# Routing and experts of the last layer in one stage, with the product down in three fp16 passes

## The diff under test

The two functions become one block. w2 is loaded with the attention's constants, and ScalarE and VectorE split it into two fp16 halves, times WSCALE. TensorE computes the products up of the first ten tiles (AHEAD) while VectorE works on the routing, and VectorE multiplies them between the steps of its chain; a ring of twelve tiles (RING) holds the results. Then each step of the loop, now unrolled in the program, has the products up of tile t and the transposes and product down of tile t - 10. The transposed tile is split into fp16 halves by ScalarE (high) and VectorE (low), and the product down is three fp16 passes over three chunks. The counts use the PSUM banks of the transposes and of the product down.

```diff
+        self.w2 = sb("e1_w2", [P, E1 * F1 // P * D])
...
+                      (self.w2[:, :], a["e1_w2"])]
...
-def route1(nc, NT, CAP, logits, consts, tgate, share):
+def experts1(nc, NT, CAP, logits, consts, tgate, yT, w1, w3, k1, ident, X, out):
+    AHEAD = 10
+    RING = AHEAD + 2
+    ISCALE = 16.0
+    W = E1 * F1
+    WC = W // P
...
+        w2 = [sb(f"w2_{h}", [P, WC * D], F16) for h in ("hi", "lo")]
+        first = sb("first", [P, 2, W])
+        inter = sb("inter", [P, RING, W])
+        iT = [sb(f"iT_{h}", [P, 2, W], F16) for h in ("hi", "lo")]
...
+        rank, total = turn, down
...
+        @block.tensor
+        def _(pe):
+            trio = [(c, i, j) for c in range(DC) for i, j in ((0, 0), (0, 1), (1, 0))]
+            def up_product(bank, t, w):
+                for q, (c, i, j) in enumerate(trio):
+                    m = pe.matmul(bank[:, 0:W], yT[i][:, c, t * P:(t + 1) * P], w[j][:, c * W:(c + 1) * W],
+                                  start=(q == 0), stop=(q == len(trio) - 1))
+                return m
+            def first_up(t):
+                if t >= 2:
+                    pe.wait_ge(ac_first, t - 1)
+                up_product(up1[t % 2], t, w1).then_inc(pe_up1, 1)
+            def second_up(t):
+                if t >= 2:
+                    pe.wait_ge(dv_ab, t - 1)
+                up_product(up3[t % 2], t, w3).then_inc(pe_up3, 1)
+            def counts():
+                pe.wait_ge(dv_hot, 1)
+                for n, (b0, b1) in enumerate(banks):
+                    for bank, left in ((rank[n], "before"), (total[n], "ones")):
+                        pe.matmul(bank[:, 0:(b1 - b0) * E1], consts[left][:, :], hot16[:, b0 * E1:b1 * E1], start=True,
+                                  stop=True).then_inc(pe_count, 1)
+            def turn_inter(t):
+                pe.wait_ge(dv_share, t + 1)
+                if t >= 2:
+                    pe.wait_ge(dv_iT, t - 1)
+                for c in range(WC):
+                    i = pe.transpose(turn[t % 2][:, c * P:(c + 1) * P], inter[:, t % RING, c * P:(c + 1) * P], ident[:, :])
+                i.then_inc(pe_turn, 1)
+            def product_down(t):
+                pe.wait_ge(ac_iT, t + 1)
+                pe.wait_ge(dv_iT, t + 1)
+                if t >= 2:
+                    pe.wait_ge(dv_x4, t - 1)
+                for c in range(WC):
+                    for i, j in ((0, 0), (0, 1), (1, 0)):
+                        m = pe.matmul(down[t % 2][:, 0:D], iT[i][:, t % 2, c * P:(c + 1) * P], w2[j][:, c * D:(c + 1) * D],
+                                      start=(c + i + j == 0), stop=(c == WC - 1 and i == 1))
+                m.then_inc(pe_down, 1)
+            for t in range(AHEAD):
+                if t == 5:
+                    counts()
+                first_up(t)
+                second_up(t)
+            pe.wait_ge(dv_w2, 1)
+            for t in range(AHEAD, NT + AHEAD + 1):
+                r = t - AHEAD
+                if t < NT:
+                    first_up(t)
+                if r < NT:
+                    turn_inter(r)
+                if t < NT:
+                    second_up(t)
+                if r >= 1:
+                    product_down(r - 1)
...
+            def copy_first(t):
+                act.wait_ge(pe_up1, t + 1)
+                if t >= 2:
+                    act.wait_ge(dv_ab, t - 1)
+                act.activation(first[:, t % 2, :], up1[t % 2][:, 0:W], ACT.Copy).then_inc(ac_first, 1)
+            def silu(t):
+                act.wait_ge(dv_ab, t + 1)
+                act.activation(inter[:, t % RING, :], inter[:, t % RING, :], ACT.Silu,
+                               scale=1.0 / WSCALE**2).then_inc(ac_silu, 1)
+            def high_inter(t):
+                act.wait_ge(pe_turn, t + 1)
+                if t >= 2:
+                    act.wait_ge(pe_down, t - 1)
+                act.activation(iT[0][:, t % 2, :], turn[t % 2][:, 0:W], ACT.Copy).then_inc(ac_iT, 1)
+            act.wait_ge(k1.landed, k1.LOADED)
+            act.activation(w2[0][:, :], k1.w2[:, :], ACT.Copy, scale=WSCALE).then_inc(ac_w2, 1)
+            act.wait_ge(dv_shift, 1)
+            act.activation(logits[:, :], logits[:, :], ACT.Exp).then_inc(ac_exp, 1)
+            copy_first(0)
+            for t in range(1, NT + AHEAD):
+                if t <= NT:
+                    silu(t - 1)
+                if t < NT:
+                    copy_first(t)
+                if t >= AHEAD:
+                    high_inter(t - AHEAD)
...
+            def product(t):
+                dve.wait_ge(ac_first, t + 1)
+                dve.wait_ge(pe_up3, t + 1)
+                if t >= RING:
+                    dve.wait_ge(pe_turn, t - RING + 1)
+                dve.tensor_tensor(inter[:, t % RING, :], first[:, t % 2, :], up3[t % 2][:, 0:W], ALU.mult).then_inc(dv_ab, 1)
+            def shares(t):
+                dve.wait_ge(ac_silu, t + 1)
+                i = inter[:, t % RING, :].rearrange("p (e f) -> p e f", f=F1)
+                dve.tensor_tensor(i, i, share[:, t:t + 1, :].rearrange("p o e -> p e o")
+                                  .broadcast_to([P, E1, F1]), ALU.mult).then_inc(dv_share, 1)
+            def low_inter(t):
+                dve.wait_ge(ac_iT, t + 1)
+                dve.tensor_tensor(iT[1][:, t % 2, :], turn[t % 2][:, 0:W], iT[0][:, t % 2, :], ALU.subtract).then_inc(dv_iT, 1)
+            def add_down(t):
+                dve.wait_ge(pe_down, t + 1)
+                dve.scalar_tensor_tensor(out=X[:, t, :], in0=down[t % 2][:, 0:D], scalar=1.0 / (WSCALE * ISCALE),
+                                         in1=X[:, t, :], op0=ALU.mult, op1=ALU.add).then_inc(dv_x4, 1)
+            def largest(slot):
+                chain(dve.tensor_reduce(best[:, slot, :], values, AX_X, ALU.max))
+                chain(dve.tensor_tensor(t_, values, wide(best[:, slot, :]), ALU.is_equal))
+                chain(dve.tensor_tensor(t_, t_, order, ALU.mult))
+                chain(dve.tensor_reduce(m_, t_, AX_X, ALU.max))
+                chain(dve.tensor_tensor(hot[:, slot, :, :], t_, wide(m_), ALU.is_equal))
+            chain(dve.tensor_reduce(m_, values, AX_X, ALU.max))
+            dve.tensor_tensor(values, values, wide(m_), ALU.subtract).then_inc(dv_shift, 1)
+            chain(dve.memset(zero[:, :], 0.0))
+            dve.wait_ge(ac_w2, 1)
+            dve.scalar_tensor_tensor(out=w2[1][:, :], in0=k1.w2[:, :], scalar=WSCALE, in1=w2[0][:, :], op0=ALU.mult,
+                                     op1=ALU.subtract).then_inc(dv_w2, 1)
             dve.wait_ge(ac_exp, 1)
-            top2(dve, chain, values, order, hot, best, t[:, :, :], m[:, :])
+            chain(dve.tensor_reduce(m_, values, AX_X, ALU.add))
+            chain(dve.reciprocal(m_, m_))
+            chain(dve.tensor_tensor(values, values, wide(m_), ALU.mult))
+            largest(0)
+            product(0)
+            chain(dve.scalar_tensor_tensor(out=values, in0=hot[:, 0, :, :], scalar=-1e30, in1=values, op0=ALU.mult,
+                                           op1=ALU.add))
+            product(1)
+            largest(1)
             dve.tensor_copy(hot16[:, :], hot[:, :, :, :].rearrange("p k t e -> p (k t e)")).then_inc(dv_hot, 1)
+            product(2)
+            chain(dve.tensor_tensor(m_, best[:, 0, :], best[:, 1, :], ALU.add))
+            chain(dve.reciprocal(m_, m_))
+            chain(dve.tensor_scalar(m_, m_, tgate, ISCALE, ALU.mult, ALU.mult))
+            chain(dve.tensor_tensor(best[:, :, :], best[:, :, :], m_.unsqueeze(1).broadcast_to([P, 2, NT]), ALU.mult))
+            product(3)
+            product(4)
             dve.wait_ge(pe_count, 2 * len(banks))
             for n, (b0, b1) in enumerate(banks):
-                dve.tensor_copy(rank_sb[:, b0:b1, :].rearrange("p b e -> p (b e)"), rank[n][:, 0:(b1 - b0) * E1])
                 i = dve.tensor_copy(count[:, b0:b1, :].rearrange("p b e -> p (b e)"), total[n][:, 0:(b1 - b0) * E1])
             chain(i)
             for e in range(E1):
                 i = dve.tensor_tensor_scan(upto[:, e, :], count[:, :, e], zero[:, :], 0.0, ALU.add, ALU.add)
+                if e == E1 // 2:
+                    product(5)
             chain(i)
             chain(dve.tensor_tensor(count[:, :, :], upto[:, :, :].rearrange("p e b -> p b e"), count[:, :, :], ALU.subtract))
-            chain(dve.tensor_tensor(count[:, :, :], count[:, :, :], rank_sb[:, :, :], ALU.add))
+            product(6)
+            for n, (b0, b1) in enumerate(banks):
+                i = dve.tensor_tensor(count[:, b0:b1, :], rank[n][:, 0:(b1 - b0) * E1].rearrange("p (b e) -> p b e", e=E1),
+                                      count[:, b0:b1, :], ALU.add)
+            chain(i)
+            product(7)
+            chain(dve.scalar_tensor_tensor(out=count[:, :, :], in0=count[:, :, :], scalar=float(CAP),
+                                           in1=hot[:, :, :, :].rearrange("p k t e -> p (k t) e"), op0=ALU.is_lt,
```

(118 more changed lines are left out.)

## The computation

```python
def _L1_ffn_ref(hidden_states, gate_w, w1, w2, w3):
    cap = math.ceil(T / E * CAP_FACTOR)
    x = hidden_states.reshape(T, H)
    probs = jax.nn.softmax(x @ gate_w.T, axis=-1)
    rw, sel = jax.lax.top_k(probs, TOP_K)
    rw = rw / rw.sum(axis=-1, keepdims=True)
    def per_expert(e, we1, we2, we3):
        mask = sel.T == e
        fm = mask.ravel()
        pos = jnp.cumsum(fm) - 1
        slot_idx = jnp.where(fm & (pos < cap), pos, cap)
        ...
        h = jax.nn.silu(xs @ we1.T * (xs @ we3.T)) @ we2.T
        w = jnp.where(valid, rw[tok, slot], 0.0)
        return (tok, h * w[:, None])
    ...
x = x + jnp.tanh(g_xattn[0]) * _L0_xattn_ref(_layernorm(x, axis=-1), ...)
x = x + jnp.tanh(g_ffn[0]) * _L0_ffn_ref(_layernorm(x, axis=-1), ...)
x = x + jnp.tanh(g_xattn[1]) * _L1_xattn_ref(_layernorm(x, axis=-1), ...)
x = x + jnp.tanh(g_ffn[1]) * _L1_ffn_ref(_layernorm(x, axis=-1), ...)
```

## Where the time went without the edit

| | before |
|---|---|
| time, median of 3 runs (lowest to highest) | 1942.37 us (1938.79 to 1945.37) |
| the profiled execution | 1942.01 us, span 1940.2 us |
| TensorE matmul busy | 1713.9 us (88%) |
| VectorE busy | 1253.4 us (65%) |
| ScalarE busy | 1070.8 us (55%) |
| GpSimd busy | 885.9 us (46%) |
| HBM | 45 GB/s over the span |

### Profiler output for the unedited kernel

One profiled execution on the slowest core, in us unless ns is written; L12 is line 12 of the kernel. 1 busy time (PEld: TensorE's weight loads), 2 busy tenths in 40 slices (PEclk: granted clock), 3 DMA queues, 4 the chain that ended last, 5 costly groups with the idle time before them and its releaser, 6 DMA issues. The chain is left out here.

```text
span 1940.2 us, 47883 instructions
## 1 busy us (share of the span) xinstructions
PE 1713.9 (88%) x13670; PEld 1249.3 (64%) x13671; DVE 1253.4 (65%) x2664; ACT 1070.8 (55%) x3153; POOL 885.9 (46%) x1239
## 2 busy tenths in 40 slices
PE   2199999999999999999979789989985999997599
PEld 1067777777777777777745455555554777775376
DVE  5577778777777877777855244444444788886543
ACT  3377777777777777777756222222222565554233
POOL 2176777677677767767700111111112556553000
PEclk9699999999999999999989899999997999998799
DMA  5111111011101101110125111111111111110011
GB/s 166 64 33 28 25 35 34 19 35 35 28 24 35 35 21 32 35 30 23 50 97 180 40 46 51 51 49 49 49 49 42 43 49 41 48 41 20 20 37 38
DMA packets 108710, 88.57 MB, mean 46 GB/s; under 512 B 48129, under 2 KB 99074, under 8 KB 108674
## 3 DMA queue, kind: packets, MB, share of 16 engines
q1 hardware_dynamic: 102146, 70.27, 12.5%
q0 software_dynamic: 6528, 17.83, 3.4%
HBM read 61.84 MB, written 26.21 MB: 45 GB/s over the span
## 5 line engine op out<-in xcount | busy, mean ns | idle before, releaser
L1319 POOL DMA_INDIRECT e_rows<-y,e_now x72 | 68.3, 949 | 397.3 <-DVE e_now L1454 397.0
L962 ACT ACTIVATE score<-score,nb,rqT 128x128 f32<-128x128 f32 x512 | 224.4, 448 | 1.3 <-DVE nb L788 1.3
L434 POOL TENSOR_TENSOR q<-q 128x512 f32<-128x512 f32 x128 | 159.1, 1275 | 19.8 <-DVE q L766 19.8
L1433 ACT ACTIVATE e_iThi<-e_turn_i 128x512 f16<-128x512 f32 x72 | 43.0, 597 | 217.3 <-PE e_turn_i L1378 217.3
L805 DVE TENSOR_TENSOR attnT_lo<-outp,attnT_hi 128x512 f16<-128x512 f32 x128 | 87.7, 685 | 104.9 <-ACT attnT_hi L976 104.9
L1463 DVE TENSOR_TENSOR e_iTlo<-e_turn_i,e_iThi 128x512 f16<-128x512 f32 x72 | 49.8, 692 | 158.4 <-ACT e_iThi L1433 158.4
L636 PE MATMUL outp<-wo_hi,attnT_hi 128*128 128x256 f16 x512 | 139.9, 273 | 1.4 <-DVE attnT_lo L805 1.4
L636 PE MATMUL outp<-wo_hi,attnT_lo 128*128 128x256 f16 x512 | 139.6, 273 | 0.0
L636 PE MATMUL outp<-wo_lo,attnT_hi 128*128 128x256 f16 x512 | 139.6, 273 | 0.0
L626 PE MATMUL outp<-PT,v 128*128 128x256 f32 x512 | 131.8, 380 | 3.8 <-DVE attnT_lo L805 3.8
L603 PE MATMUL score<-kT,qT 128*128 128x128 f32 x1024 | 135.2, 275 | 0.0
(11 more groups left out here) (318 smaller groups left out, 5314.5 us busy)
## 6 DMA issues: line engine op xcount, KB each, us to landing
sorted<-e_result SPq DMA_DIRECT2D x72, 128.0 KB, 1.7
split_b_stage<-in_e_w SPq DMA_DIRECT2D x16, 512.0 KB, 4.1
raw<-rope_tables SPq DMA_DIRECT2D x192, 32.0 KB, 2.0
xt<-in_x SPq DMA_DIRECT2D x32, 128.0 KB, 2.3
ctx<-in_ctxT SPq DMA_DIRECT2D x32, 128.0 KB, 2.2
rope_tables<-table SPq DMA_DIRECT2D x4, 1024.0 KB, 4.4
xres<-in_x SPq DMA_DIRECT2D x32, 128.0 KB, 2.1
y<-yn SPq DMA_DIRECT2D x32, 128.0 KB, 1.7
```

The costliest lines, as they stand in the source:

```text
L434: pool.tensor_tensor(y, y, z, ALU.add).then_inc(po_add, 1)
L962: i = act.activation(part, part, ACT.Exp, bias=nb[:, w % 2, m:m + 1], scale=rqT[:, w // 2, pair:pair + 1], accum_out=es[:, w % 2, m:m + 1])
L1319: pool.indirect_dma_start(rows[:, k, :], None, y1, bass.IndirectOffsetOnAxis(ap=now[:, k:k + 1], axis=0)).then_inc(rows_in[k], 16)
```

## Expected

TensorE was to bound the full tiles and VectorE the last ten: shares at 1821.5 us, then 71, 17 and 4.5 us, ending near 1914, about 26 us earlier. Taking 24 off gave 1918 us, between 1909 and 1930.

## On the chip

Change in run time: -1.8%.

The kernel after takes 1909.73 us (median of 4 runs, 1906.97 to 1913.34) against 1943.87 us for the kernel before beside it: ratio 0.9821, 95% interval 0.9802 to 0.9840, 34.1 us less. The profiled execution has a span of 1905.9 us (before 1940.2). Nothing ahead of the new stage explains it: VectorE's first routing operation starts at 1791.74 us, 0.49 us earlier than before. The stage from there to the end of the span shrank from 147.97 to 114.16 us.

What follows compares the result with a forecast made beforehand.

Steps and rivals of the forecast that it cites:

- TensorE bounds the full tiles: Experts' loop: TensorE, busy throughout at 3.54 us a tile before, stays the bound; a full tile then takes about 3.22 us.
- a product down of nine fp16 passes: TensorE in each expert tile: nine fp16 instructions take 0.98 us, against about 1.30 us by pitch for six fp32 ones.
- the routing chain ends later: VectorE's routing: with ten added products, the first tile's shares come at 1821.5 us, 3.6 us after the old first product.
- the ten last tiles cost 17 us: End of the experts' loop, no ups left: three VectorE operations of about 0.56 us a tile bound it, 17 us.
- 22 full tiles take 71 us: Experts' loop after the shares: 22 tiles with all their parts at 3.22 us each make 71 us.
- The three terms: Routing and experts: shares at 1821.5 us, 71 us of full tiles, then 17 us of last tiles and 4.5 us for the end.
- the lower clock at the start: Start of the stage on TensorE: clock at 0.50, perhaps held there by VectorE's gaps for some tiles, costing a few us.
- The way to a slower kernel: Experts' loop paced by VectorE: 4.1 us for 22 tiles, 2.6 us for the last ten, about 1946 us; slower given 0.03.

## Looking back

### Why the prediction was right, and too small

The main cause: TensorE's products up of ten tiles, which stood behind the routing, now run beside it. The stage that routes and computes the experts went from 148.0 to 114.2 us, 33.8 less. A tile without ups is about 1.94 us shorter (3.57 against 1.63 us with the fp32 product), so ten of them take 19.4 us out of the time behind the routing, while the routing chain on VectorE grew by 4.2 us (21.9 to 26.1): about 15 us net, an estimate, and the largest single part, though not more than half. The runs with a shorter lead bear it out: with the ups of two tiles ahead instead of ten the stage took 128.1 us, 13.9 more, and with six 122.8, 8.6 more; 2.4 us of each is TensorE's lower clock behind a pause.

The cheaper product down gives 9.3 us: with it alone put back to fp32 the stage took 123.5 us. It paid only in the new block: alone, in the kernel before, it made the kernel slower (ratio 1.0028), since there the product down follows the transposes of its tile in the same step and waits for the low part.

Another 3.7 us is the gap between the routing's end and the first product up, and most of it was a wait for w2. In the kernel before, TensorE's first product up waits for the load of w2, which begins with the block and lands 3.2 us later, though w2 is read only by the product down:

```profile
1814.67 0.34 SPq L2183 DMA_DIRECT2D e_w<-in_e_w  x1
```

The kernel after loads w2 with the attention's constants. An earlier load alone, with the two blocks kept, was not run, so these 3 us are not shown to need the merger or the lead. About 2.5 us more is the lower clock at which the first ups ran behind the routing before (16 matmuls from 1817.88 to 1822.97 us, 0.32 us apart instead of 0.16). That leaves about 3 us that no run separates.

Point by point:

- That TensorE bounds the full tiles, and a product down of nine fp16 passes costs it about 0.32 us less: right. The period of a tile went from 3.58 us with the fp32 product to 3.26; the prediction had 3.54 and 3.22, since it divided a window of 92 us by 26 tiles of which one was cut. It counted this saving for the new loop without asking whether the split hides there. It does: in the kernel after, the product down starts 2.9 us behind the end of the low part that it reads. With the passes alone in the old pipeline it did not hide, and the stage took 5.2 us more.
- That the routing chain ends later, but by less than the gap behind it: right, and mis-sized. The first tile's shares were put at 1821.5 us and ended at 1818.5, 0.5 of it because the stage began earlier. A product between two steps of the chain costs 0.47 to 0.48 us, not the 0.56 assumed. The low part of w2 lasts 0.96 us but cost only 0.4, since most of it lies in VectorE's wait for ScalarE's exponential (from the subtraction ahead of the exponential to the sum behind it 1.54 us after, 1.14 before). Besides, VectorE waited only 0.56 and 0.97 us in the chain.
- That the ten last tiles cost 17 us by three VectorE operations of 0.56 us each: the largest error. They come every 1.34 us (1888.35 for the first transposes to 1900.41 for the last, nine steps). One of the three, the addition of 128x256, lasts only 0.42 us; and VectorE starts its next operation before the last one's recorded end: the starts are 0.47, 0.34 and 0.51 us apart for operations of 0.56, 0.42 and 0.55 us, 1.32 us together. TensorE's own work of such a tile is as long, 1.31 us (0.32 for the transposes and 0.99 for the passes), so that both engines are full and the rows do not tell which of them sets the pace. These tiles and the end took 17.6 us, not 21.5. Timeline of VectorE in the kernel after:

```profile
1888.89 0.55 DVE L2231 TENSOR_TENSOR e_inter<-e_inter,e_share 128x384 f32<-128x384 f32 x1
...
1889.40 0.56 DVE L2236 TENSOR_TENSOR e_iT_lo<-e_turn,e_iT_hi 128x384 f16<-128x384 f32 x1
...
1889.87 0.41 DVE L2240 SCALAR_TENSOR_TENSOR X<-e_down,X 128x256 f32<-128x256 f32 x1
...
1890.20 0.55 DVE L2231 TENSOR_TENSOR e_inter<-e_inter,e_share 128x384 f32<-128x384 f32 x1
```

- That 22 full tiles take 71 us: they took 69.8 from the first transposes on, but the nearness is partly luck. At the measured 3.26 us they would be 71.7; one first product up had already run before the shares, and one product down falls behind the stretch, 1.96 us together, which the sum did not consider.
- The three terms together, 3.0 for the chain, 1.2 for the full tiles and 4.0 for the last tiles and the end, are, but for rounding, the 8.1 us between the span forecast, near 1914, and the 1905.9 measured. Two more microseconds had been kept back for the lower clock at the start: it was there, but TensorE's granted clock was back at 1.00 by 1797 us, inside the routing, where TensorE then waited for VectorE anyway (0.20 us at 1798.99 and 1.39 at 1804.46).
- The way to a slower kernel, VectorE's four operations and handshakes pacing the full tiles, did not come: TensorE was busy 69.88 of 69.90 us there, VectorE 41.5. A pacing by ScalarE and VectorE did come when the fp16 passes were put into the old pipeline alone: 3.745 us a tile against 3.58 before.

So the forecast of 1918 us (24 less) was right in kind and took in about 70% of the 34.1 us. All its errors but one lie on the same side, too slow, and the measured 1909.73 us is only 0.7 us above the lower end of the range.

### What to carry to other kernels

When a chain on one engine holds back a stage bound by another, count what the second engine can do without the chain's result, and what each piece costs the chain: here 1.92 us of TensorE against about 0.5 us of VectorE a tile. Before a matmul is made cheaper by splitting its operand, check that the split hides: if the product must follow it in the same step, the circle through the other engines can become the bound; here one step more of distance hid it. Look at what the first instruction of a stage waits for: here it was the load of a weight that only a later product reads. Where an engine runs operations that do not wait for each other, add up the distances between starts and not the durations.

### What the runs showed of the hardware

TensorE's clock made the lead worth more than its work. With ten tiles of lead TensorE paused 1.0 us before the first transposes and the granted clock stayed 1.00, the higher of its two levels (2.4 GHz), up to the last transposes (1900.8 us). With six it paused 7.9 us, the clock fell to 0.50, the lower level (1.2 GHz), and the part behind the shares was 2.4 us longer than the tiles account for. With two the pause was 7.3 us and the loss the same 2.4; there the clock had already fallen to 0.50 in an earlier pause of 6.2 us, before the counts. The first transposes behind the long pause, with six and with two:

```profile
1818.04 0.90 PE L2149 MATMUL e_turn<-ident,e_inter 128*128 128x128 f32 x3 [7.87 <-DVE e_inter L2233]
```

```profile
1816.59 0.90 PE L2149 MATMUL e_turn<-ident,e_inter 128*128 128x128 f32 x3 [7.33 <-DVE e_inter L2233]
```

VectorE's operations that nothing holds back overlap at their ends. Timeline of VectorE in the kernel after: the chained steps, each waiting for the one before, start 0.59 us apart, and the operation behind a product starts 0.48 us after it, though all last 0.55 to 0.56 us.

```profile
1796.02 0.56 DVE L2245 TENSOR_TENSOR e_t<-logits,e_best 128x384 f32<-128x384 f32 x1
1796.61 0.56 DVE L2246 TENSOR_TENSOR e_t<-e_t,order 128x384 f32<-128x384 f32 x1
...
1798.38 0.55 DVE L2226 TENSOR_TENSOR e_inter<-e_first,e_up 128x384 f32<-128x384 f32 x1
1798.86 0.55 DVE L2262 SCALAR_TENSOR_TENSOR logits<-e_hot,logits 128x384 f32<-128x384 f32 x1
```

The Trainium skill, in "VectorE: DVE Perf Modes", section "The DRAIN you can't avoid", says that a semaphore after each operation costs nothing over one at the end. The rows above do not contradict it: the product raises a semaphore too, and the operation behind it starts 0.48 us later. What costs here is waiting for that semaphore, 0.59 us from start to start.
